# Eight-head attention on chunks of one destination tile instead of pairs of chunks

### What does this kernel compute?

```python
q_dst = Q[dst]
kt = _typed_transform(K[src], W_E[l], edge_type)
scores = jnp.sum(q_dst * kt, axis=-1) / scale
scores = scores * mu[l].T[edge_type]
m = jax.ops.segment_max(scores, dst, num_segments=N)
e = jnp.exp(scores - m[dst])
s = jax.ops.segment_sum(e, dst, num_segments=N)
w = e / (s[dst] + 1e-10)
agg = jax.ops.segment_sum(V[src] * w[..., None], dst, num_segments=N)
```

### What does the change do?

The pair layout goes: its gathers, transposes, tables and their stores and loads. The eight-head passes use the single-chunk layout that the four-head layer has: 440 chunks, in 27 whole windows and a half one. A unit is one chunk with one matmul and one addition, so a window has 16 units. There are now four banks for weighted sums (three before) and two for query products (three before). The order of VectorE's work is written anew; TensorE's order stays.

```diff
-PAIRS = (E + 255 * T) // 256
-PAIRS += -PAIRS % 8
-CH = 2 * PAIRS
...
-    ORDER_V_DOTS = order("s0 W0 P6 s1 R0 W1 P7 s2 t D1 s3 A0 R1 W2 D2 s4 A1 W3 D3 A2 s5 R2 A3 s6 A4 s7 R3 A5")
+    ORDER_V_DOTS = order("s0 W0 P12 s1 P13 R0 P14 W1 P15 s2 t D1 s3 A0 R1 A1 W2 A2 D2 A3 s4 A4 W3 A5 D3 A6 s5 A7 R2 A8 "
+                         "s6 A9 s7 A10 R3 A11")
...
-        NQ, UC = WC // 4, 2 if lay.pair else 1
-        NU, NB = WC // UC, 3 if dots else 5
+        NQ, NU, NB, QB = WC // 4, WC, 4 if dots else 5, 2
...
-            pq = [s.ps(f"pq{k}", [P, 512]) for k in range(3 if dots else 1)]
+            pq = [s.ps(f"pq{k}", [P, 512]) for k in range(QB if dots else 1)]
...
-                                last = nc.tensor.matmul(pq[k % 3][:, (c % 2) * D:(c % 2 + 1) * D], lhs,
-                                                        Qs[:, bass.ds(tl[p], 1), r, :].rearrange("p a d -> p (a d)"),
+                                last = nc.tensor.matmul(pq[k % QB][:, (c % 2) * D:(c % 2 + 1) * D], lhs,
+                                                        Qs[:, bass.ds(tl[c], 1), r, :].rearrange("p a d -> p (a d)"),
...
-                        for c in range(UC):
-                            last = nc.tensor.matmul(pp[(w * NU + n) % NB][:, 0:W8], oh[:, w % 2, UC * n + c, :], one(w, UC * n + c, 0, W8),
-                                                    start=(c == 0), stop=(c == UC - 1))
+                        last = nc.tensor.matmul(pp[(w * NU + n) % NB][:, 0:W8], oh[:, w % 2, n, :], one(w, n, 0, W8),
+                                                start=True, stop=True)
...
-                        e.wait_ge(s_in, 32)
-                        for g, n in enumerate(LN):
-                            nc.gpsimd.indirect_dma_start(
-                                out=rtp[0:n, g, :], out_offset=None, in_=rec.rearrange("(c e) f -> c (e f)", e=P),
-                                in_offset=bass.IndirectOffsetOnAxis(ap=map_i[0:n, g:g + 1], axis=0)).then_inc(s_ip, 16)
...
-                        ties(lastp, dstp, CH)
-                        for k in range(bank_p):
-                            breaks(pen_p, NW, k, bank_s).then_inc(s_pv, 1)
-                        spread(link, NWS, part_s, 0)
-                        rows(NW)
-                        spread(link_p, NW, part_p, part_s)
```

More of the change, by code:

```diff
@@ L41 @@
 WC = P // HD
-NW = CH // WC
 NWS = -(-CHS // WC)
@@ L46 @@
 LG = 4
-LN = [min(P, CH - g * P) for g in range(LG)]
 LNS = [min(P, CHS - g * P) for g in range(LG)]
@@ L53 @@
 NHALF = WC // 2 * P
-assert CH % WC == 0 and 0 < LN[-1] and 0 < LNS[-1] and 0 < EXTRA < EP and NSORT % 2 == 0 and CH <= 512
+assert 0 < LNS[-1] and 0 < EXTRA < EP and NSORT % 2 == 0 and CHS <= 512
 assert NWS * WC - CHS == WC // 2 and NWS >= T
-Lay = namedtuple("Lay", "nw pair tile lo lo_row pen link")
+Lay = namedtuple("Lay", "nw tile lo lo_row pen link")
 assert EJ == RG * RP and EJ % SORT_J == 0
@@ L131, in build @@
     X = keep("X", [P, T + 1, D])
-    idx3_i = keep("idx3_i", [P, CH], I32)
-    map_i = keep("map_i", [P, LG], I32)
+    idx3_i = keep("idx3_i", [P, CHS], I32)
     H = keep("H", [P, T, D])
@@ L365, in build @@
             send = s.sb("send", [P, T + 1])
[L366 to L372, removed]
             upper = s.sb("upper", [P, P])
@@ L387, in build @@
             q_f = s.sb("q_f", [T, CHS])
-            qp_f = s.sb("qp_f", [T, PAIRS])
-            own = s.sb("own", [T, 2, T])
-            ends = s.sb("ends", [T, 2])
+            own = s.sb("own", [T, T])
+            ends = s.sb("ends", [T, 1])
             tiles_s = s.sb("tiles_s", [1, CHS], I32)
-            tiles_p = s.sb("tiles_p", [1, PAIRS], I32)
             s_vp, s_up, s_mp, s_qt, s_qm = (s.sem(n) for n in ("vp", "up", "mp", "qt", "qm"))
-            s_qp, s_qn, s_ts, s_kt = (s.sem(n) for n in ("qp", "qn", "ts", "kt"))
+            s_ts, s_kt = (s.sem(n) for n in ("ts", "kt"))
             drow = s.sb("drow", [EP, 2, SORT_J, EP], I32)
@@ L504, in _ @@
                             relation_copy(u - 18)
-                    e.wait_ge(s_ts, 2)
+                    e.wait_ge(s_ts, 1)
                     e.dma_start(keep_ts, tiles_s[:, :]).then_inc(s_kt, 16)
-                    e.dma_start(keep_tp, tiles_p[:, :]).then_inc(s_kt, 16)
                     for t in range(NSORT - 3, NSORT):
                         y_out(t)
-                    e.wait_ge(s_kt, 32)
+                    e.wait_ge(s_kt, 16)
                     e.wait_ge(s_ho, 16 * LAYERS * NT * HALVES)
@@ L705, in _ @@
                             e.wait_ge(s_up, 4)
-                            B.do(nc.vector.tensor_tensor(own[:, 0, :], send[0:T, 1:T + 1], ident[0:T, 0:T], ALU.mult))
-                            B.do(nc.vector.tensor_copy(qp_f[:, :], q_i[:, 0:PAIRS]))
+                            B.do(nc.vector.tensor_tensor(own[:, :], send[0:T, 1:T + 1], ident[0:T, 0:T], ALU.mult))
                             B.step(nc.vector.tensor_copy(q_f[:, :], q_i[:, :]))
-                            B.step(nc.vector.tensor_reduce(ends[:, 0:1], own[:, 0, :], AX.X, ALU.add))
+                            B.step(nc.vector.tensor_reduce(ends[:, 0:1], own[:, :], AX.X, ALU.add))
                             nc.vector.tensor_scalar(q_f[:, :], q_f[:, :], ends[:, 0:1], None, ALU.is_ge).then_inc(s_qt, 1)
@@ L713, in _ @@
                             nc.vector.tensor_scalar(tiles_s[:, :], pty[0:1, 0:CHS], float(T - 1), None, ALU.min).then_inc(s_ts, 1)
[L714 to L740, removed]
@@ L828, in build, with tables @@
     neg_i = keep("neg_i", [P, P])
-    def tables(es, pair):
-        nw, n, steps_ = (NW, CH, PAIRS) if pair else (NWS, CHS, CHS)
+    def tables(es):
         own = lambda name, shape, dt=F32: es.enter_context(nc.sbuf_tensor(nc.make_name(name, True), shape, dt))
-        return Lay(nw, pair, own("tile_", [1, steps_], I32), own("lo_", [P, n]), lo_row_p if pair else lo_row_s,
-                   own("pen", [P, nw, P + 1], BF16), own("link", [P, nw, 2 * LH], BF16))
+        return Lay(NWS, own("tile_", [1, CHS], I32), own("lo_", [P, CHS]), lo_row_s,
+                   own("pen", [P, NWS, P + 1], BF16), own("link", [P, NWS, 2 * LH], BF16))
     def tiles_at(engine, table, i, n):
@@ L862, in attend @@
         US = NU // NS
-        quads = lambda w: NQ if lay.pair or w < nw - 1 else NQ // 2
+        quads = lambda w: NQ if w < nw - 1 else NQ // 2
         count = lambda w: QU * quads(w)
@@ L934, in _ @@
                             if dots and w:
-                                e.wait_ge(s_mul, 3 + (w - 1) * NP + 2 * q + 2)
+                                e.wait_ge(s_mul, QB + (w - 1) * NP + 2 * q + 2)
                             if w >= (1 if dots else RW):
@@ L981, in T1 @@
                             e.wait_ge(s_fc, w)
-                        e.wait_ge(s_red, ((w + 1) * NQ + 2) if dots else w + 3)
+                        e.wait_ge(s_red, (w * NQ + quads(w) + 2) if dots else w + 3)
                         nc.tensor.transpose(sc_t, scw[:, w % 2, :, :].rearrange("p h c -> p (h c)"), ident[:, :]).then_inc(s_T1, 1)
@@ L1008, in agg @@
                             e.wait_ge(s_ex, w + 1)
-                        if dots and n == NU - 1:
+                        if dots and n == NU - 2:
                             e.wait_ge(s_mp, w + 1)
@@ L1028, in _ @@
                                 qrows(r, tl, p)
-                            elif kind == "h" and 0 < r < nw:
+                            elif kind == "h" and 0 < r < nw and p < 2 * quads(r):
                                 qhalf(r, tl, p)
-                            elif kind == "n" and r + 1 < nw:
+                            elif kind == "n" and r + 1 < nw and p < 2 * quads(r + 1):
                                 qhalf(r + 1, tn, p)
@@ L1096, in _ @@
                             columns(2 * r + 2)
-                        if dots and r >= 2:
+                        if dots and r >= 2 and quads(r - 2) == NQ:
                             own_share(r - 2)
@@ L1108, in _ @@
                     C, M = Link(e, s_d), Link(e, s_ma)
-                    e.sem_inc(s_mul, 3 if dots else 2)
+                    e.sem_inc(s_mul, QB)
                     e.sem_inc(s_red, 2)
@@ L1125, in dot @@
                         nc.vector.tensor_tensor(prod[:, q % 2, p % 2 * 2:p % 2 * 2 + 2, :], span(w, 2 * p, 2 * p + 2, at_k, at_k + D),
[L1126 removed]
+                                                pq[k % QB][:, :].rearrange("p (c d) -> p c d", c=2), ALU.mult).then_inc(s_mul, 1)
                     def red(w, q):
[L1129 removed]
+                        e.wait_ge(s_mul, QB + w * NP + 2 * q + 2)
                         nc.vector.tensor_reduce(scw[:, w % 2, :, 4 * q:4 * q + 4].rearrange("p h c -> p c h"),
@@ L1220, in _ @@
                         for kind, p in order_v:
-                            if kind == "s" and r < nw:
+                            if kind == "s" and r < nw and p < 2 * quads(r):
                                 dot(r, p)
-                            elif kind == "R" and r < nw:
```

(142 more changed lines are left out.)

40 lines of the change are left out of this document (2 added, 38 removed).

### What does the profiler show before the change?

The page is one execution under the profiler, slowest core; times in us unless marked ns, Lnnn a source line. Parts: engine busy times, 40 slices in busy tenths (PEclk is TensorE's granted clock), DMA queues, the critical chain, the costliest instruction groups (busy, mean ns, idle before and its releaser), DMA issues. The chain is left out here.

```text
span 6991.0 us, 89379 instructions
## 1 busy us (share of the span) xinstructions
PE 4570.1 (65%) x25295; PEld 3331.4 (48%) x25295; DVE 3961.7 (57%) x9708; ACT 3539.4 (51%) x9146; POOL 3624.4 (52%) x3889
## 2 busy tenths in 40 slices
PE   7766454445667366665767895677895767794453
PEld 5444333323444234444545694555794555682332
DVE  5322222335667366675877655778655777772323
ACT  6333232334444344455666565666565666564554
POOL 3555566655662666505666225666225666215664
PEclk6555666666667576777888897888897888996666
DMA  2111233333442444346666336666336676333332
GB/s 86 56 51 49 77 90 92 92 97 105 112 112 62 114 114 112 93 141 199 195 194 194 108 102 190 196 195 196 114 98 193 193 197 192 123 110 113 93 92 87
DMA packets 411181, 878.56 MB, mean 126 GB/s; under 512 B 98215, under 2 KB 218825, under 8 KB 407249
## 3 DMA queue, kind: packets, MB, share of 16 engines
q0 software_dynamic: 209680, 608.73, 31.3%
q1 hardware_dynamic: 201025, 264.11, 11.9%
HBM read 755.91 MB, written 117.69 MB: 125 GB/s over the span
## 5 line engine op out<-in xcount | busy, mean ns | idle before, releaser
L939 POOL DMA_INDIRECT ring<-tab_kv,idx_i x1044 | 993.5, 952 | 742.6 <-issue 286.0
L939 POOL DMA_INDIRECT ring<-tab_z,src_i x880 | 839.3, 954 | 493.0 <-issue 244.7
L1015 PE MATMUL pp<-ring,scratch 128*128 128x264 f32 x1760 | 781.0, 577 | 441.2 <-DVE acc L1213 241.2
L1388 PE MATMUL pp<-ring,oh 128*128 128x256 f32 x1760 | 618.6, 506 | 630.5 <-DVE acc L1522 311.2
L958 PE MATMUL pq<-Qs,oht 128*128 x4176 | 680.6, 310 | 441.8 <-DVE X L1125 264.6
L1213 DVE TENSOR_TENSOR acc<-acc,pp 128x264 f32 x1576 | 668.3, 424 | 378.8 <-PE pp L1015 98.1
L1522 DVE TENSOR_TENSOR acc<-acc,pp 128x256 f32 x880 | 370.5, 421 | 891.2 <-DMA rows_i<-in_dst 279.3
L1045 ACT ACTIVATE oht<-oht,part_c 128x1024 bf16<-128x1024 bf16 x284 | 325.2, 1145 | 986.4 <-DMA oht<-lo_row_p 488.8
L1388 PEld LDWEIGHTS pp<-ring,oh 128*128 128x128 f32 x1760 | 416.1, 252 | 833.4 <-issue 679.3
L958 PEld LDWEIGHTS pq<-Qs,oht 128*128 128x128 bf16 x4176 | 436.5, 109 | 663.5 <-issue 534.9
L1015 PE MATMUL pp<-ring,X 128*128 128x264 f32 x2088 | 648.0, 440 | 133.8 <-DVE acc L1213 56.9
(11 more groups left out here) (382 smaller groups left out, 9174.7 us busy)
## 6 DMA issues: line engine op xcount, KB each, us to landing
oht<-lo_row_p SPq DMA_DIRECT2D x174, 256.0 KB
oht<-lo_row_s SPq DMA_DIRECT2D x110, 256.0 KB
drow<-in_dst SPq DMA_DIRECT2D x25, 1024.0 KB
tab_h<-hs SPq DMA_DIRECT2D x25, 1024.0 KB, 4.4
tab_kv<-X SPq DMA_DIRECT2D x50, 396.0 KB
tab_kv<-X SPq DMA_DIRECT2D x50, 384.0 KB
ring<-tab_kv,idx_i POOLq DMA_INDIRECT x1044
ring<-tab_z,src_i POOLq DMA_INDIRECT x880
```

The lines of the kernel that those rows point to most:

```text
L939: nc.gpsimd.indirect_dma_start(out=one(w, c, 0, row), out_offset=None, in_=table, in_offset=bass.IndirectOffsetOnAxis(ap=idx[:, w * WC + c ...
L1015: last = nc.tensor.matmul(pp[(w * NU + n) % NB][:, 0:W8], oh[:, w % 2, UC * n + c, :], one(w, UC * n + c, 0, W8), start=(c == 0), stop=(c ...
L1388: last = nc.tensor.matmul(bank[:, c * D:(c + 1) * D], oh[:, b, 2 * k + c, :], ring[:, b, k, c, :], start=True, stop=True)
```

### What were the times without the change?

| | |
|---|---|
| median of three runs | 6993.61 us |
| profiled execution | 6992.68 us, span 6991.0 us |
| TensorE matmul busy | 4570.1 us (65%) |
| VectorE busy | 3961.7 us (57%) |
| ScalarE busy | 3539.4 us (51%) |
| GpSimd busy | 3624.4 us (52%) |
| eight-head gathers | 1392 (1044 + 348), 0.95 us each |

### What was expected?

The prediction took a loop of query product, broadcast load and ScalarE to set the passes' period, with no engine full. It summed -112 - 25 + 58 = -79 us to 6915 us, between 6835 and 7010.

### Did it help?

Slower: a run takes 3.4% more time than it did.

| | before | after |
|---|---|---|
| median, same chip | 6991.81 us (6972.83 to 6997.78, 8 runs) | 7229.73 us (7216.49 to 7234.87, 8 runs) |
| profiled span | 6991.0 us | 7221.6 us |

The ratio is 1.0343 (95% interval 1.0332 to 1.0355): slower by 238 us.

The account below looks back on a forecast made before the run.

Parts of the forecast that it names:

- No engine is full, so a loop of query product, broadcast load and ScalarE sets the period: Eight-head passes: this loop, not VectorE's 19.8 us of work, was taken to set the 24.8 us window.
- Fewer windows: Eight-head passes: without padding of pairs, 27.5 windows instead of 29 a pass, at an unchanged period, save 112 us.
- The setup: Ahead of the first edge sum: without the pair tables' gathers and GpSimd's 30.7 us stop, an estimated 25 us saved.
- VectorE has room, so I let 0.7 of 2.7 us a window through: Eight-head passes: eight more additions a window cost VectorE 223 us, mostly filling its idle time; 58 us added.
- Two query banks tie TensorE closer to VectorE: Eight-head passes: two query banks and single-chunk sums couple the engines more tightly; covered within the 58 us, no separate size.
- The way to the other side that was named, 7080 us,: Eight-head passes: VectorE's 5.0 us idle a window stays, all 223 us of additions show; slower overall was given 0.20.

### Why was the prediction wrong?

**The main cause.** The kernel became 238 us slower because a window of the eight-head passes grew from 24.8 to 28.9 us, for two reasons. Eight more additions a window put 2.4 us on VectorE's work, and most of it shows in the time: cutting eight of the sixteen to 8 columns took 158 us off the time, while VectorE's work fell by 178 us by the additions' own durations and by 165 us by its busy time. And taking one of three PSUM banks from the query products, which the change gives to the weighted sums, costs some 142 us: with three banks each the single-chunk kernel took 1.0099 of the time before, with two for the products and three for the sums 1.0304. VectorE then stands for 6.6 us a window instead of 4.4: TensorE's signal that a product is done comes late, and with two banks no further product is at hand.

**"No engine is full, so a loop of query product, broadcast load and ScalarE sets the period."** The first half held, the second failed, and the rest leaned on it. It was read from ScalarE's idle time, which that load ended; but an engine that waits for its turn shows such a wait anyway. VectorE's own waits in the kernel before point elsewhere: from 3300 to 3800 us it stood 72 us ahead of dots, and in about 57 of them the product's row had already ended, so by the rows the product no longer waited for its one-hot columns; its signal was missing. The period is VectorE's work plus waits for TensorE: with half of the additions narrowed the work fell from 22.0 to 20.0 us and the idle time only from 6.9 to 6.6; with the gathers left out and the same broadcast loads a window took 23.9 us, 22.0 of them work, and with the gathers cut to 8 columns, so that the loads had little traffic beside them, it still took 28.2.

**Fewer windows, -112 us.** 27.5 windows instead of 29 in each pass, at the old period: the windows did go, and their time was lost in the longer period. No run measured this term alone.

**The setup, -25 us.** Measured 26: the first gather of the eight-head passes starts at 3143.72 instead of 3169.47 us, and the stop of 30.7 us on GpSimd is gone.

**"VectorE has room, so I let 0.7 of 2.7 us a window through", +58 us.** This is the step that failed: the idle time was taken for room. Measured by narrowing, about 158 / 178, nine tenths of an addition's cost, reaches the end: some 200 us of the 223 at full price. With three banks each, so without the price of the bank, a window took 26.5 us instead of 24.5 with 2.5 us more work: about four fifths came through, some 165 us. The 5 us of idle time were for the greater part waits for TensorE's signals, which the extra work hardly fills.

**"Two query banks tie TensorE closer to VectorE."** Named, and put inside the 58 us without a price of its own. With one bank fewer for the query products and nothing else changed it was worth 142 us. The changed trace shows how: the product of a window's first dot ends by its row at 4727.95, its signal comes at 4733.65, the dot starts at 4733.77; TensorE has one further product ahead and then waits for that dot. The Trainium skill, "Perfetto Trace Analysis", section "Tensor Engine Instruction (MATMUL, LD_WEIGHTS)", says that the profiler's end of a matmul is an estimate and that the signal follows only when PSUM has acknowledged the writes. The trace agrees that the row's end is not the signal, by 5.7 us here.

**Left out.** A pass ends later after its last dot, 36.6 us instead of 23.2, which is 40 us over three passes.

**The way to the other side that was named, 7080 us,** was nearly right for the additions (the idle time stays, and most of them show) and too low by 150 us. It left out the price of the query bank, 142 us, and the 40 us at the ends of the passes, and took the additions at full price. The terms with the measured sizes: -112 - 26 + 200 + 142 + 40 = +244 us, against 238. That they come so close is partly luck: the 200 us hold some of the 40 (14 of the 158 us that narrowing saved lay behind the last dots), and the price of the bank was measured in a kernel with three banks for sums and one addition placed earlier, which was 0.4% faster than the changed one.

**Left open.** Why TensorE's signals come late. The waits need the gathers: with none, no dot waited and the kernel took 6846.74 us, where the kernel before took 6950.77 on that chip; with gathers of 8 columns instead of 520 it stayed at 1.033 of the kernel before. Whether it is their issue on GpSimd or their completion signals, and where TensorE is held, wasn't tried; nor was another order of TensorE's work, which might hide the loss of the bank.

### What carries over to other kernels?

Idle time of an engine is room only if the next piece of work could run in it: here it stood between a producer's signal and its reader, and most of the added work came on top of it. A PSUM bank moved from one producer to another is a change of its own, with a price of its own: here it cost more than the shorter layout gained (142 us against an estimated 112 and a measured 26), so try the split of banks alone before it goes along with another change. If single chunks are wanted here, three banks each is the better split, and still 1% slower than the pairs.

### What did the runs show of the hardware?

TensorE's signals were late while GpSimd gathered. In the changed kernel the first dot of a window waited 4.7 to 6.2 us in eight windows one after the other (4400 to 4640 us), for a product that had ended long before by its row. In the stretch shown GpSimd's last gather ends at 4760.54 + 0.95 = 4761.49 and the dot starts 1.8 us later, at 4763.28; in five of those eight windows it started 1.8 to 1.9 us after the end of the last gather, in the other three 0.4 to 1.2 us. With the gathers left out the gap is gone. That is a regularity, not a cause.

The data that the gathers move had no part in it that shows: at 43 GB/s instead of 166 the idle time was 6.6 us a window as against 6.9. The Trainium skill, "SBUF — State Buffer", section "SBUF: two separate sides", says that the engines' ports and the DMA's into SBUF are separate and can't contend. These two runs agree as far as the traffic goes.

The releaser that a view names can be a leftover. The gap ahead of the first dot is put down to a load of a weight of another stage, 100.3 us in 500, and the semaphore events show that the query product's signal ended it.
